# ScalarE copies a block's values and sums out of PSUM, VectorE weighs them from SBUF

### Which function is being tuned?

```python
h = tokenizer(x)                                  # batch norm, 3x3 depthwise conv, linear
h = concatenate([cls_tok, h], axis=1)             # (2, 4097, 256)
a = layernorm(h)
Q, K, V = a @ Wq + bq, a @ Wk + bk, a @ Wv + bv
h = h + softmax(Q @ K.T / sqrt(256)) @ V
z = layernorm(h)
probs = softmax(z @ gate_w + gate_b); idx = argmax(probs)   # one expert a token, in order, up to its capacity
h = h + probs[idx] * (relu(z @ w1[idx] + b1[idx]) @ w2[idx] + b2[idx])
```

### Which lines change?

ScalarE gets a new step, `ep_raw`: after the last value product of a block it copies the values (128 x 2 x 256) from PSUM into the columns 0 to 255 of `row` and the sums (128 x 2) into `rs`, and raises `freed`. Where a pair begins, the waits for the stores of the pair before (`o_out`, `r_out`) move with it. VectorE waits for `freed` and reads both from SBUF, and then raises a new semaphore, `weighed`, on which ScalarE's use of `ck_w` now waits.

```diff
+def ep_raw(nc, g, s, act, j):
+    n, half = j // 2 + 1, slice(j % 2 * 2, j % 2 * 2 + 2)
+    act.wait_ge(s.pv, (j + 1) * UNITS)
+    if j % 2 == 0:
+        act.wait_ge(s.o_out, n * 16)
+        act.wait_ge(s.r_out, n * 16)
+    nc.scalar.activation(g.row[:, half, 0:D], g.ps[:, 0:2, 0:D], ACT.Copy)
+    nc.scalar.activation(g.rs[:, half], g.ps[:, 0:2, D], ACT.Copy)
+    act.drain().then_inc(s.freed, 1)
+
 def ep_evacuate(nc, g, s, dve, j):
     n, half = j // 2 + 1, slice(j % 2 * 2, j % 2 * 2 + 2)
     w, rs = g.ck_w[:, j % 2], g.rs[:, half]
-    dve.wait_ge(s.pv, (j + 1) * UNITS)
+    dve.wait_ge(s.freed, j + 2)
     if j % 2 == 0:
-        dve.wait_ge(s.o_out, n * 16)
-        dve.wait_ge(s.r_out, n * 16)
         dve.wait_ge(s.hb, n)
     dve.wait_ge(s.ck_exp, j + 1)
-    nc.vector.scalar_tensor_tensor(out=rs, in0=g.ps[:, 0:2, D], scalar=g.sc[:, 5:6], in1=w, op0=ALU.mult, op1=ALU.add)
+    nc.vector.scalar_tensor_tensor(out=rs, in0=rs, scalar=g.sc[:, 5:6], in1=w, op0=ALU.mult, op1=ALU.add)
     dve.drain()
     nc.vector.reciprocal(rs, rs)
     dve.drain()
     for u in range(2):
         t = j % 2 * 2 + u
-        nc.vector.scalar_tensor_tensor(out=g.row[:, t, D:2 * D], in0=g.ps[:, u, 0:D], scalar=g.rs[:, t:t + 1],
+        nc.vector.scalar_tensor_tensor(out=g.row[:, t, D:2 * D], in0=g.row[:, t, 0:D], scalar=g.rs[:, t:t + 1],
                                        in1=g.hb[:, t], op0=ALU.mult, op1=ALU.add)
     nc.vector.tensor_tensor(g.ck_c[:, half], rs, w, ALU.mult)
-    dve.drain().then_inc(s.freed, 1)
+    dve.drain().then_inc(s.weighed, 1)
...
             for t in range(STEPS):          # ScalarE's program
+                j = valued(t, 1)
+                if j is not None:
+                    ep_raw(nc, g, s, act, j)
                 if 0 <= t - 1 < TOTAL:
                     keep(t - 1)
...
                     act.wait_ge(s.ck_sub, j + 1)
-                    wait(act, s.freed, j)
+                    wait(act, s.weighed, j - 1)
```

More of the change, by code:

```diff
@@ L1856, in tower @@
              "p_hi2 p_lo2 pv qk kept maxed r_t diag settled c_qk c_maxed c_turned c_top c_spread c_sub c_high "
-             "c_low c_pv freed ck_made ck_read ck_sub ck_exp counted")
+             "c_low c_pv freed ck_made ck_read ck_sub ck_exp counted weighed")
     s.handles = semaphores(nc, names)
@@ L1863, in tower @@
      s.c_turned, s.c_top, s.c_spread, s.c_sub, s.c_high, s.c_low, s.c_pv, s.freed, s.ck_made, s.ck_read,
-     s.ck_sub, s.ck_exp, s.counted) = s.handles
+     s.ck_sub, s.ck_exp, s.counted, s.weighed) = s.handles
     s.x_in, g.settled = (s.x_in0, s.x_in1), s.settled
```

### What did one profiled run look like?

One profiled execution on the slowest core, in us unless ns is written; L12 is line 12 of the kernel. 1 busy time (PEld: TensorE's weight loads), 2 busy tenths in 40 slices (PEclk: granted clock), 3 DMA queues, 4 the chain that ended last, 5 costly groups with the idle time before them and its releaser, 6 DMA issues. The chain is left out here.

```text
span 2593.3 us, 50015 instructions
## 1 busy us (share of the span) xinstructions
PE 2291.9 (88%) x18646; PEld 1817.4 (70%) x18646; DVE 1711.4 (66%) x3311; ACT 1433.1 (55%) x2440; POOL 1073.8 (41%) x1011
## 2 busy tenths in 40 slices
PE   3879999999999984889999999999982988888896
PEld 1446888888888873446888888888871655555564
DVE  3893666666766673893666766766663777777775
ACT  2345566666666662345566666666661655555653
POOL 0243344444444461243344444445462244444442
PEclk9999999999999997999999999999995999989998
DMA  2000000100101012000000100110023133333310
GB/s 87 25 32 9 10 18 18 34 17 18 34 21 30 18 35 89 25 32 9 10 18 18 34 18 18 34 33 19 18 66 98 27 96 90 92 89 100 90 43 21
DMA packets 87768, 103.17 MB, mean 40 GB/s; under 512 B 30733, under 2 KB 65814, under 8 KB 87532
## 3 DMA queue, kind: packets, MB, share of 16 engines
q1 hardware_dynamic: 71980, 69.66, 9.0%
q0 software_dynamic: 13376, 30.34, 4.3%
q10 hardware_dynamic: 2176, 0.01, 0.0%
HBM read 59.14 MB, written 45.21 MB: 40 GB/s over the span
## 5 line engine op out<-in xcount | busy, mean ns | idle before, releaser
L681 PE MATMUL ps<-arena 128*128 128x256 f16 (+4 forms) x3136 | 895.6, 286 | 67.8 <-DVE arena L1611 35.5
L682 PE MATMUL ps<-arena 128*128 128x256 f16 (+4 forms) x3136 | 895.0, 285 | 0.0
L683 PE MATMUL ps<-arena 128*128 128x256 f16 (+4 forms) x3136 | 894.6, 285 | 0.0
L989 POOL TENSOR_TENSOR arena<-arena 128x512 f16<-128x512 f32 x512 | 561.0, 1098 | 699.5 <-ACT arena L1031 691.2
L1020 ACT ACTIVATE arena<-ps 128x512 f32<-128x512 f32 x512 | 306.0, 598 | 525.2 <-PE ps L683 524.8
L1182 PE MATMUL ps<-arena 128*128 128x257 f16 x2048 | 561.1, 274 | 28.3 <-DVEq L721 28.3
L1079 DVE TENSOR_TENSOR arena<-ps,arena 128x512 f32<-128x512 f32 x480 | 331.1, 690 | 360.2 <-ACT arena L1020 357.1
L1184 PE MATMUL ps<-arena 128*128 128x257 f16 x2048 | 558.1, 273 | 0.0
L1183 PE MATMUL ps<-arena 128*128 128x256 f16 x2048 | 557.7, 272 | 0.0
L681 PEld LDWEIGHTS ps<-arena 128*128 128x128 f16 (+1 forms) x3136 | 308.2, 98 | 172.0 <-issue 55.6
L1025 ACT ACTIVATE arena<-arena,score 128x512 f32<-128x512 f32 x512 | 365.4, 714 | 0.0
(11 more groups left out here) (237 smaller groups left out, 2571.3 us busy)
## 6 DMA issues: line engine op xcount, KB each, us to landing
token_rows<-arena SPq DMA_DIRECT2D x16, 1026.0 KB
arena<-in_L_ffn_w SPq DMA_DIRECT2D x16, 1024.0 KB, 7.7
arena<-in_xT SPq DMA_DIRECT2D x16, 512.0 KB, 4.2
residual_rows<-arena SPq DMA_DIRECT2D x16, 512.0 KB, 2.9
arena<-residual_rows SPq DMA_DIRECT2D x16, 512.0 KB, 4.4
out_tokens<-arena SPq DMA_DIRECT2D x16, 512.0 KB
arena<-token_rows,arena POOLq DMA_INDIRECT x88, 4.0
out_tokens<-arena POOLq DMA_INDIRECT x88, 2.7
```

Source lines behind the costliest of these rows:

```text
L681: nc.tensor.matmul(out, x_hi, y_hi, start=start and i == 0, stop=False)
L682: nc.tensor.matmul(out, x_hi, y_lo, start=False, stop=False)
L683: last = nc.tensor.matmul(out, x_lo, y_hi, start=False, stop=stop and i == len(parts) - 1)
L989: pool.tensor_tensor(g.pl[:, v % RING], kept(v), g.ph[:, v % RING], ALU.subtract).then_inc(s.p_lo2, 1)
```

### How fast was the old version?

| | |
|---|---|
| median of 3 runs | 2600.44 us |
| the profiled execution | 2595.3 us, span 2593.3 us |
| busy over the span | TensorE 2291.9, VectorE 1711.4, ScalarE 1433.1, GpSimd 1073.8 us |
| busy from 330 to 970 us (attention of the first image, 640 us) | TensorE 625.44, VectorE 432.17, ScalarE 406.64, GpSimd 309.88 us; granted clock 0.99 |
| all waits of L1182 (first value product) for L721 (`freed`) | 28.3 us in 14 cases, longest 6.9 |
| ScalarE on 128x2 elements (L1049) | 295 ns each |

### What was predicted before the run?

TensorE was taken to set the pace in attention, its waits for VectorE's release capping the gain at 28 us. The sum was 2600.4 - 16 - 1 + 2 = 2585 us, range 2577 to 2593.

### What happened to the run time?

The kernel now needs 0.8% less time.

The changed kernel takes 2582.72 us (median of 5 runs, 2577.01 to 2583.99) against 2603.93 us for the kernel before in 5 runs (2598.04 to 2605.50): a ratio of 0.992, 95% interval 0.9908 to 0.9931. It is 21 us faster, where 15 were forecast.

The account below looks back on a forecast made before the run.

Parts of the forecast that it names:

- About 12 of the 14 waits go, 16 us: First value product of a block, waiting for VectorE's release: about 12 of 14 waits vanish, 1.3 us each, 16 us won.
- The other two hang on a store of the rows, 1 us back: Two remaining release waits: the new copy also awaits the store, but a chain of 1.0 instead of 1.5 us returns 1 us.
- ScalarE's new work is off the path: Attention: some 30 us of added ScalarE work costs nothing, as ScalarE idles 211 us for scores in one image's stretch.
- VectorE starts 1.4 us later at the other boundaries and takes that up in the block: Other block boundaries: VectorE's start, about 1.4 us later, is absorbed by its 153 us of idle time for score copies.
- The end of an image costs 1.1 us twice: End of each image, where nothing overlaps: the copy adds 1.1 us, twice, entered as +2 us.
- The strongest way to the other side: Store-delayed copies block ScalarE, late VectorE delays the next shift: 32 boundaries lose 0.9 us each, 2612 us; slower had chance 0.04.

### Why was the prediction right, and what it missed?

The prediction was right in direction, in mechanism and in the range: 2585 us forecast, 2582.72 measured, range 2577 to 2593. That the time came within 3 us is partly luck. The gain was forecast 6 us too small (15 against 21), and the time it was taken from, 2600.44, was 3.5 us below the 2603.93 of the later runs; the two errors work against each other.

**The cause.** The kernel is faster because ScalarE gives the two value banks back sooner than VectorE could, at the boundaries where VectorE comes late from the routing of a pair of blocks: at the one looked at, ScalarE is done 1.3 us before TensorE asks (419.5 against 420.77), where VectorE had made it wait 1.29 us. TensorE's waits for the banks fell from 28.3 us in 14 cases to 10.3 us in 2, and the two images' value work shrank by 20.5 us. When the copies were kept and only the release was put back behind VectorE's weighing, the waits were 37.2 us and the kernel took 2619.71 us against 2605.98 for the kernel before. When, without any copy, a piece of the routing was moved behind the evacuation and GpSimd's table writes with it, the same twelve short waits vanished and the kernel before fell to 2594.48 us against 2605.39; that is half of the change's gain, as the moved work brought 6.7 us of other waits. So it is the time of the release, and neither the copy nor the reading from SBUF, that pays.

**"About 12 of the 14 waits go, 16 us".** Right in number, low in price: 12 of the 14 went, and their idle time was 16.2 us, but each cost another 0.16 us: in a stream TensorE's products start 0.11 us apart and take 0.27 each, and across a wait this overlap is lost. So they cost 18.1 us. At the boundary looked at, ScalarE's copies ended at 419.5 and TensorE began at 420.77 without idle time. The copy of 512 columns took 0.589 us (0.60 was used) and that of the sums 0.17 (0.3 was used, with a drain).

**"The other two hang on a store of the rows, 1 us back".** Right in kind: 12.1 us before, 10.3 after, 1.8 us back. They are the last even boundary of each image, where no score products are left to cover the release. After, TensorE stood still there for 4.7 us, while ScalarE waited 4.45 us for the store:

```profile
943.47 0.60 ACT L709 ACTIVATE arena<-ps 128x512 f32<-128x512 f32 x1 [4.45 <-DMA token_rows<-arena]
944.18 0.22 DVE L722 SCALAR_TENSOR_TENSOR rs<-rs,sc,ck_w 128x2 f32<-128x2 f32 x1 [3.04 <-ACTq L711]
...
944.29 0.27 PE L1195 MATMUL ps<-arena 128*128 128x257 f16 x1 [4.68 <-ACTq L711]
```

With the copy in a buffer that no store reads, the wait for the banks fell to 0.9 us in that image, but VectorE waited for the store instead and TensorE 4.3 us for the low parts of the weights behind it; 2587.00 us, no gain.

**"ScalarE's new work is off the path".** Right: the score copy at the boundary began 0.17 us after the new copies, still waiting for TensorE's scores. What the prediction had not counted is that ScalarE waits for the store of rows in 11 cases, 14.3 us, not in 2. Two of them are the long ones; the other nine cost TensorE nothing, since twelve waits vanished all the same (in the first image's stretch they come to 7.4 - 4.45 = 3.0 us).

**"VectorE starts 1.4 us later at the other boundaries and takes that up in the block".** Right in kind, and too high: it idled 1.01 us for the copy at one such boundary (462.96), where it had not idled before, and then its first weighing operation took 0.58 us instead of 0.22, because GpSimd was in the middle of an operation (the last part tells how). It idled 46.5 us in 22 cases in all, the ends of images among them, while its idle time for ScalarE's score copies fell by 50 us (357.1 to 326.8 before the running maximum, 76.3 to 56.2 before the first copy of a block). No new wait of TensorE arose from it. How little room there was is seen with VectorE itself making the copies: about a microsecond more of its work a boundary brought 8.3 us of new waits for the shift and the transposes between 330 and 930 us, and 2616.26 us.

**"The end of an image costs 1.1 us twice".** Too high: TensorE's waits for the normalized rows there rose from 11.4 to 12.9 us, 1.5 for both images, and the time from the last value product to the experts from 53.9 to 54.6.

**The sum.** It was -16 - 1 + 2 = -15 us. By the traces it is -20.5 for the value work and +1.5 for the two ends, -19.0 us; by the medians -21. The terms that were mis-sized are the twelve short waits (-16 forecast, -18.1 measured), the two long ones (-1 forecast, -1.8 measured) and the ends of the images (+2 forecast, +1.5 measured). Another 0.6 us came from shorter work at half the granted clock behind the long waits, for which the prediction had no term. The 2 us between traces and medians are not explained; single runs of either kernel spread over some 7 us.

**The strongest way to the other side** was that copies held up by row stores would block ScalarE and delay the shift. The first half happened (14.3 us of ScalarE's waits), the second did not: but for the long ones these waits were short, and at the boundary at 422 us ScalarE had had 0.91 us of idle time in that place.

### What carries over to other kernels?

When an accumulator in PSUM is not doubled, look at the boundary where its next user waits, and ask which engine is idle when the last product ends: give that engine a bare copy and the release, and leave the arithmetic to the engine that comes late. The Trainium skill, PSUM — Partial Sum Buffer, section "Summary: rules for kernel authors", says "Evacuate promptly — 2 MiB is tight"; the trace agrees for this one pair of banks, with 18.0 us of waits gone, and the run in which VectorE made the copies (2616.26 us) shows that this must not be at the cost of an engine that another chain needs two steps later. A wait for a store does not go away by moving it to another engine, if that engine's next step feeds the same consumer; and in an in-order engine a small piece moved one step later can hold back what stands behind it (2638.50 us until GpSimd's table writes were moved as well).

### What did the runs show of the hardware?

VectorE's weighing was no quicker from SBUF: 128x256 elements with PSUM as the source took 480 ns in the median before, and 483 ns with SBUF as the source after (the second tensor operand is in SBUF in both). The small operation on the sums (128x2) took 220 ns from PSUM, and 220 from SBUF wherever GpSimd was not in a TENSOR_TENSOR. The Trainium skill, Perfetto Trace Analysis, section "Optimizing Scalar/DVE Operations", gives VectorE an access overhead of about 60 ns on SBUF and 125 ns on PSUM; these rows show no such difference for this operation, and the measurement decides.

What reading from SBUF did change is whom VectorE meets. After the change the small operation took 220 to 222 ns in 16 cases and 577 to 582 in the other 16, so its median of 400 ns stands for no case. All 16 long ones began 0.53 us into an operation of GpSimd and ended just after it; none of the short ones did. The same split, 16 and 16, is in each of the three experiments built on the changed kernel. At 462.96 us in the changed kernel:

```profile
462.43 1.09 POOL L999 TENSOR_TENSOR arena<-arena 128x512 f16<-128x512 f32 x1 [1.54 <-ACT arena L1041]
...
462.96 0.58 DVE L722 SCALAR_TENSOR_TENSOR rs<-rs,sc,ck_w 128x2 f32<-128x2 f32 x1 [1.01 <-ACTq L711]
```

GpSimd ended at 463.52, VectorE at 463.54. The weighing out of PSUM in the kernel before did not wait in this way: 32 of its 64 operations of 128x256 began inside such an operation of GpSimd, and all 64 took 473 to 486 ns. The same is part of why VectorE came late in the kernel before. One conversion of the routing, 128x4 elements within SBUF, took 1.01 us at the boundary at 422 us and in ten more of its 18 cases, each time until GpSimd's operation had ended; in the other seven it took 0.15 to 0.16 us:

```profile
420.32 1.09 POOL L989 TENSOR_TENSOR arena<-arena 128x512 f16<-128x512 f32 x1 [1.89 <-ACT arena L1031]
420.42 1.01 DVE L887 CAST tok_i<-tok_f 128x4 int32<-128x4 f32 x1
```

So some 0.85 us of the lateness that made TensorE wait there was VectorE standing behind GpSimd. No run moved one away from the other, so what that would gain is not shown.

The same copy of 128x512 out of PSUM took ScalarE 0.589 us and VectorE 0.693 us in the medians, so handing it to ScalarE also made it shorter.

After a stretch in which TensorE stood still, its granted clock fell and its products took 0.42 us instead of 0.27 for some 3 us. In the windows of the changed kernel (busy time of TensorE, its weight loads, VectorE, ScalarE and GpSimd, then the granted clock, the share of the DMA engines and GB/s) this is

```profile
942.00:944.00 2.00, 0.00 (x0) 0.00 (x0) 0.00 (x0) 0.53 (x2) 1.70 (x2) 1.00 0.03 8
944.00:946.00 2.00, 1.71 (x11) 1.36 (x12) 1.55 (x6) 1.90 (x5) 1.39 (x3) 0.73 0.01 0
946.00:948.00 2.00, 2.00 (x12) 1.41 (x10) 2.00 (x3) 1.33 (x3) 1.98 (x3) 0.50 0.02 1
948.00:950.00 2.00, 2.00 (x18) 1.69 (x17) 1.88 (x3) 1.15 (x2) 1.44 (x2) 0.91 0.00 0
```

The idle time is 4.7 us, up to 944.29, and then the clock is at the lower of its two levels (1.2 of 2.4 GHz) around 946 to 948. The kernel before shows the same at 0.50 after its wait of 5.2 us; the waits of 1.3 us left the clock at 1.00. So a long wait also costs clock behind it, and the short ones that the change removes did not.

The rows' store that the changed kernel waits for at the long wait was issued by SyncE at 935.97 us. It ran at 269 GB/s up to 940; in the three microseconds from 940 to 943 the core's DMA moved only 60, 10 and 16 GB/s. The last packet ended at 942.89, and ScalarE, which waited for it, went on at 943.47. So 0.6 us pass between the last packet and the copy, and some 3 us of ScalarE's wait are the slow tail of the store, 11 per cent of its bytes.
